# An attention and expert-FFN layer on eight cores: score stacks as two fp32r parts on 32-row quadrants, key spread right behind the rope, FFN tiles in halves among the first maxima

### What does this kernel compute?

```python
def attn(xn, Wq, Wk, Wv, Wo):                # D = 8, 32 query heads, 8 key/value heads
    Q = apply_rope((xn @ Wq.T).reshape(b, s, 32, 8), cos, sin)
    K = apply_rope((xn @ Wk.T).reshape(b, s, 8, 8), cos, sin)
    V = (xn @ Wv.T).reshape(b, s, 8, 8)
    K, V = repeat(K, 4, axis=2), repeat(V, 4, axis=2)
    probs = softmax(einsum('bqhd,bkhd->bhqk', Q, K) / sqrt(8), axis=-1)
    return einsum('bhqk,bkhd->bqhd', probs, V).reshape(b, s, 256) @ Wo.T

def ffn(xn, router_w, sg, su, sd, w_gate, w_up, w_down):   # shared 256 wide, 8 experts of 128, top 2
    shared = silu(xn @ sg) * (xn @ su) @ sd
    combine = top2(softmax(xn @ router_w))
    y = (silu(xn @ w_gate[e]) * (xn @ w_up[e])) @ w_down[e]       # for each expert e
    return shared + sum_e(combine[:, e] * y[e])

xn = layernorm(x)                            # x: 2 x 1024 x 256, float32
out = x + attn(xn, ...) + ffn(xn, ...)
```

### What does the change do?

The stacks have two fp32r parts in place of three bf16 ones: 24 rows and 2 for the maxima, so that four key heads stand on the four 32-row quadrants and there are two sets (`QUADS`) instead of four. The first set serves groups 0 to 3 and is spread on TensorE, by a matrix that GpSimd now writes; the second comes from memory in four loads of queries and eight of keys. Maxima are split in two parts instead of three and turned in fp32r. The query spread follows the key projection directly, then the values, then the key spread. The plain FFN tiles no longer stand ahead of the maxima: gate and up are separate half tiles, one before each of the 12 first maxima (tiles 0 and 1 plain fp32, 2 to 5 fp32r), and the other four tiles go into the steps, one to a group. The free conditions of the ring's first banks follow the new order.

```diff
+QUADS = 2
+IN_QUAD = KV // QUADS
+SQ = P // IN_QUAD
+MR = 2
+QPART = (0, 0, 1)
+KPART = (1, 0, 0)
 NP = len(QPART)
 SR = NP * D
-MR = 3
-SH = P // 2
-PAIRS = KV // 2
 ROWS_USED = MR + SR
...
+PLAIN = 2
+
+LOGIT_BANK, Q_BANK, V_BANK, K_BANK = 0, 1, 1, COLLECT
 TURN_BANK = [2, 3, 4, 5]
 Q_SPREAD = [2, 3, 4, 5]
-K_SPREAD = [0, 1, 6, 7]
-PLAIN = 2
-PLAIN_BANK = [1, 2]
+K_SPREAD = [6, 7, 2, 3]
...
+def place_of(v):
+
+    return v // 4, v // 2 % 2, v % 2
+
+
+def group(v, e):
+
+    quad, _, h = place_of(v)
+    return quad * IN_QUAD + h * 2 + e
...
-    jobs = []
-    ffn = PLAIN
+    jobs = [("half", 0)]
     for m in range(LEAD):
         jobs.append(("max", m))
         if m == UNITS + 1:
             jobs.append(("turn", 0))
         if m == 2:
             jobs.append(("comb", 0))
-        if m % 2 == 1 and ffn < FT:
-            jobs.append(("ffn", ffn))
-            ffn += 1
...
+    ffn = LEAD // 2
...
-        if i % KT == KT // 2 and ffn < FT:
-            jobs.append(("ffn", ffn))
+        if i % KT == KT // 2 - 1 and ffn < FT:
+            jobs += [("half", 2 * ffn), ("half", 2 * ffn + 1)]
...
+        q_stacks = nc.dram_tensor("q_stacks", (P, NP, 2, OWN), F32).ap()
+        k_stacks = nc.dram_tensor("k_stacks", (P, NP, 2, CW), F32).ap()
...
-        parts = sb("parts", [P, 2, 3, BLK], BF16)
-        q_stack = sb("q_stack", [P, PAIRS, 2, 2, OWN], BF16)
-        k_stack = sb("k_stack", [P, PAIRS, S], BF16)
+        parts = sb("parts", [P, 2, 2, BLK], F32R)
+        q_stack = sb("q_stack", [P, QUADS, 2, 2, OWN], F32R)
+        k_stack = sb("k_stack", [P, QUADS, S], F32R)
+        spread = sb("spread", [P, 2, 2, 2, P], F32R)
...
-        neg_parts = sb("neg_parts", [P, 2, ROWS // 2, 2, SH], BF16)
+        neg_parts = sb("neg_parts", [P, 2, ROWS // 2, P], F32R)
...
-            elif place == PLAIN_BANK[1]:
-                eng.wait_ge(gu_kept, PLAIN)
-            elif place in Q_SPREAD[2:]:
+            elif place < 2:
+                eng.wait_ge(v_kept, place + 1)
+            elif place < 4:
+                eng.wait_ge(k1_kept, 1)
+            elif place < 6:
                 eng.wait_ge(q1_kept, 1)
-            elif place in K_SPREAD[2:]:
-                eng.wait_ge(k1_kept, 1)
+            else:
+                eng.wait_ge(k0_kept, 1)
...
+            def load_q():
+                for e in range(IN_QUAD):
+                    to = q_stack[e * SQ + MR:e * SQ + ROWS_USED, 1, :, :, :].bitcast(F32)
+                    sp.dma_start(to.rearrange("r t a s -> r (t a) s"), rows_of(q_stacks, IN_QUAD + e)).then_inc(q_in, 16)
+
+            def load_k():
                 for half in range(2):
-                    for e in range(2):
-                        to = k_stack[e * SH + MR:e * SH + ROWS_USED, p, half * BLK:(half + 1) * BLK]
+                    for e in range(IN_QUAD):
+                        to = k_stack[e * SQ + MR:e * SQ + ROWS_USED, 1, half * BLK:(half + 1) * BLK].bitcast(F32)
                         sp.dma_start(to.rearrange("r (c s) -> r c s", s=CW),
-                                     rows_of(k_stacks, 2 * p + e, half * BLK // CW, (half + 1) * BLK // CW)
-                                     ).then_inc(k_in[p][half], 16)
-
-            for part in range(3):
-                store_parts(0, part)
-            for part in range(3):
-                store_parts(1, part)
-            sp.wait_ge(filled, 3)
-            sp.wait_ge(q_filled, 1)
-            sp.wait_ge(stored[0], 16 * 3)
-            load_q(1)
-            sp.wait_ge(stored[1], 16 * 3)
-            load_k(1)
-
+                                     rows_of(k_stacks, IN_QUAD + e)[:, half * BLK // CW:(half + 1) * BLK // CW, :]
+                                     ).then_inc(k_in[half], 16)
...
+            pool.memset(spread[:, :, :, :, :].bitcast(F32), 0.0).then_inc(spread_zero, 1)
             pool.memset(v_aug[:, :, :, :], 1.0).then_inc(filled, 1)
-            pool.memset(neg_parts[:, :, :, :, :].bitcast(F32), 0.0).then_inc(filled, 1)
-            pool.memset(k_stack[:, 1:PAIRS, :].bitcast(F32), TWO_ONES).then_inc(filled, 1)
+            pool.wait_ge(spread_zero, 1)
+            pool.wait_ge(marks_in, 16)
+
+            def spread_ones(r, part, b):
+
+                js = [j for j in range(NP) if (QPART, KPART)[r][j] == part]
+                to = spread[:, r, part, b, :].rearrange("p (e c) -> p e c", e=IN_QUAD)[:, :, MR:ROWS_USED]
+                to = to.rearrange("p e (d j b) -> p e d j b", d=HALF, j=NP)[:, :, :, js[0]:js[-1] + 1, b]
+                ones = rep[:, 0:IN_QUAD * HALF].rearrange("p (e d) -> p e d", e=IN_QUAD)
+                pool.tensor_copy(to, ones.unsqueeze(3).to_broadcast((P, IN_QUAD, HALF, len(js)))).then_inc(spread_set, 1)
+
+            for r in range(2):
+                for part in range(2):
+                    for b in range(2):
+                        spread_ones(r, part, b)
+            pool.memset(neg_parts[:, :, :, :].bitcast(F32), 0.0).then_inc(filled, 1)
+            pool.memset(q_stack[:, 1, :, :, :].bitcast(F32), 0.0).then_inc(filled, 1)
+            pool.memset(k_stack[:, 1, :].bitcast(F32), 1.0).then_inc(filled, 1)
...
+                link(pool.tensor_copy(own[:, :, :, 0], neg_max[:, h, :, :]))
+                pool.tensor_tensor(own[:, :, :, 1], neg_max[:, h, :, :], own[:, :, :, 0].bitcast(F32), ALU.subtract
+                                   ).then_inc(neg_split, 1)
...
+            def first_high():
+                act.wait_ge(rope_sum, 1)
+                act.activation(parts[:, 0, 0, :], rope_a[:, 0, :], ACT.Copy).then_inc(high_part, 1)
...
+            keep_spread(q_spread, Q_SPREAD[0], q_stack[:, 0, 0, :, :], q0_kept)
+            keep_spread(q_spread, Q_SPREAD[2], q_stack[:, 0, 1, :, :], q1_kept)
+            act.activation(x_high[:, :, :], xnT[:, :, 0:OWN], ACT.Copy).then_inc(x_rounded, 1)
             act.wait_ge(vr_ready, 2)
             keep_values(V_BANK, OT, NT, KV * D)
+            keep_spread(k_spread, K_SPREAD[0], k_stack[:, 0, 0:BLK].rearrange("p (c s) -> p c s", c=2), k0_kept,
+                        bias=edge)
+            for m in range(PLAIN, PLAIN + 2):
+                round_weights(m)
...
+                if kind == "half" and n % 2:
+                    keep_gate_up(n // 2)
+                    if PLAIN + 2 + 2 * (n // 2) < FT:
+                        for m in range(PLAIN + 2 + 2 * (n // 2), PLAIN + 4 + 2 * (n // 2)):
+                            round_weights(m)
...
+            def low(r):
+                dve.wait_ge(high_part, r + 1)
+                nc.vector.tensor_tensor(parts[:, r, 1, :], rope_a[:, r, :], parts[:, r, 0, :].bitcast(F32), ALU.subtract
+                                        ).then_inc(low_part, 1)
...
             rope(0)
             top_of_logits()
-            first_rest(0)
+            low(0)
             rope(1)
-            third_part(0)
+            second_high()
+            low(1)
             invert_sum()
-            first_part()
-            first_rest(1)
-            second_part()
-            third_part(1)
+            dve.wait_ge(marks_in, 16)
             keep_spread()
...
             def spread_part(r, part):
 
-                if part == 0:
-                    pe.wait_ge(spread_in, 16)
-                pe.wait_ge([part1, part2, part3][part], r + 1)
+                pe.wait_ge((high_part, low_part)[part], r + 1)
                 for b in range(2):
                     for c in range(CHUNKS):
                         rows = slice(c * KV * HALF, (c + 1) * KV * HALF)
-                        last = nc.tensor.matmul(pb((Q_SPREAD, K_SPREAD)[r][c])[:, 0:CW], spread_w[rows, r, part, b, :],
+                        last = nc.tensor.matmul(pb((Q_SPREAD, K_SPREAD)[r][c])[:, 0:CW], spread[rows, r, part, b, :],
                                                 parts[rows, r, part, b * CW:(b + 1) * CW],
-                                                start=(part == 0 and b == 0), stop=(part == 2 and b == 1))
-                if part == 2:
+                                                start=(part == 0 and b == 0), stop=(part == 1 and b == 1))
+                if part == 1:
                     last.then_inc((q_spread, k_spread)[r], 1)
...
             project_k()
+            pe.wait_ge(spread_set, 8)
+            for part in range(2):
+                spread_part(0, part)
+            pe.wait_ge(qk_read, 2)
             for t in range(OT, NT):
                 values(t)
-            pe.wait_ge(qk_read, 2)
-            gate_up_plain(0)
-            for part in range(3):
-                spread_part(0, part)
+            pe.wait_ge(qk_read, 4)
             pe.wait_ge(q0_kept, 1)
-            gate_up_plain(1)
-            pe.wait_ge(qk_read, 4)
-            pe.wait_ge(v_kept, 2)
-            pe.wait_ge(gu_kept, 1)
-            for part in range(3):
+            for part in range(2):
                 spread_part(1, part)
...
+                    rows = slice(quadrant(v, e), quadrant(v, e) + ROWS_USED)
                     free_bank(pe, ("max", m), e)
```

(128 more changed lines are left out.)

260 lines of the change are left out of this document (101 added, 159 removed).

### What does the profiler show before the change?

How to read it: one execution, slowest core, us unless ns; L and a number is a source line. 1 busy time by engine, 2 the same in 40 slices (tenths; PEclk the granted TensorE clock), 3 DMA queues, 4 the chain that set the end, 5 groups by cost and what they waited for, 6 DMA issues and landing times.

```text
span 149.6 us, 2926 instructions; the slowest of 8 cores (142.3 to 149.6 us)
## 1 busy us (share of the span) xinstructions
PE 130.9 (88%) x1134; PEld 62.6 (42%) x1134; DVE 106.0 (71%) x157; ACT 96.2 (64%) x145; POOL 66.5 (44%) x105
## 2 busy tenths in 40 slices
PE   6854789967997879989989999999989999999992
PEld 2243638935584723423522322322323322323991
DVE  5438728512899689589669979989989986371562
ACT  3033650153964577789698898889988989996000
POOL 8100000845661992892894591760896922000000
PEclk9999555579999999999999999999999999999999
DMA  5899991740009990001001001001201001011102
GB/s 87 105 308 330 316 340 57 246 105 0 0 4 338 197 360 21 4 0 37 0 4 35 0 4 35 0 0 39 70 0 39 0 0 37 4 35 53 41 16 70
DMA packets 9741, 12.49 MB, mean 83 GB/s; under 512 B 1136, under 2 KB 7040, under 8 KB 9472
## 3 DMA queue, kind: packets, MB, share of 16 engines
q1 hardware_dynamic: 9296, 11.84, 26.0%
q10 hardware_dynamic: 432, 0.47, 1.4%
HBM read 9.41 MB, written 2.89 MB: 82 GB/s over the span
## 4 chain that ended last, share of the span: by engine, by line
PE 60%; ACT 18%; issue 7%; DMA 7%; DVE 5%; SPq 1%; ACTq 1%; POOL 1%
PE psum L955 17%; ACT probs L587 10%; PE psum L904 9%; PE psum L928 9%; DMA res<-x 7%; PE psum L940 6%; PE psum L978 5%; PE psum L861 4%; PE psum L832 4%; DVE unit_max L733 3%; ACT q_stack L579 3%; PE psum L819 2%; PE psum L797 2%; ACT gu L554 1%; ACT gate L553 1%
## 5 line engine op out<-in xcount | busy, mean ns | idle before, releaser
L733 DVE TENSOR_REDUCE unit_max<-psum 128x2 f32<-128x1024 f32 (+1 forms) x75 | 76.3, 1062 | 11.1 <-PE psum L904 10.7
L587 ACT ACTIVATE probs<-psum 128x1024 f32<-128x1024 f32 (+1 forms) x73 | 64.2, 922 | 7.2 <-PE psum L928 6.4
L955 PE MATMUL psum<-probs,v_aug 128*32 128x256 f32 x512 | 40.7, 391 | 0.5 <-ACT probs L587 0.3
L904 PE MATMUL psum<-k_stack,q_stack 51*128 51x512 bf16 x128 | 29.4, 380 | 4.7 <-ACT probs L587 3.5
L928 PE MATMUL psum<-q_stack,k_stack 51*128 51x512 bf16 x128 | 25.2, 386 | 0.2
L955 PEld LDWEIGHTS psum<-probs,v_aug 128*32 128x32 f32 x512 | 10.1, 108 | 18.1 <-issue 14.2
L928 PEld LDWEIGHTS psum<-q_stack,k_stack 51*128 51x128 bf16 x128 | 6.3, 92 | 25.5 <-issue 14.4
L904 PEld LDWEIGHTS psum<-k_stack,q_stack 51*128 51x128 bf16 x128 | 8.8, 94 | 15.8 <-ACT probs L587 11.8
L425 POOL CAST neg_parts<-neg_max 128x8 bf16<-128x8 f32 x8 | 1.7, 218 | 28.7 <-DVE neg_max L740 28.7
L409 POOL TENSOR_TENSOR w_gu_low<-gu,w_gu_high 128x512 fp32r<-128x512 f32 x8 | 10.0, 1282 | 2.8 <-ACT w_gu_high L558 2.8
L553 ACT ACTIVATE gate<-psum 128x256 f32<-128x256 f32 x10 | 3.8, 383 | 10.5 <-PE psum L940 7.4
(11 more groups left out here) (100 smaller groups left out, 162.0 us busy)
## 6 DMA issues: line engine op xcount, KB each, us to landing
gu<-wgu SPq DMA_DIRECT2D x10, 256.0 KB, 8.6
w_dn<-wdn SPq DMA_DIRECT2D x1, 1280.0 KB, 6.6
res<-x SPq DMA_DIRECT2D x4, 256.0 KB, 8.8
xn<-weights_by_expert SPq DMA_DIRECT2D x1, 1024.0 KB, 5.3
heads_out<-heads SPq DMA_DIRECT2D x8, 128.0 KB, 1.7
q_stack<-q_stacks SPq DMA_DIRECT2D x6, 96.0 KB, 3.8
k_stack<-k_stacks SPq DMA_DIRECT2D x12, 48.0 KB, 3.3
spread_all<-spread SPq DMA_DIRECT2D x1, 384.5 KB, 7.5
```

Source lines behind the costliest of these rows:

```text
L587: act.activation(probs[:, i % PSLOTS, part * BLK:(part + n) * BLK], psum[:, bank:bank + n, :].rearrange("p b n -> p (b n)"), ACT.Exp, scal ...
L733: nc.vector.tensor_reduce(unit_max[:, g % 2, a * OT + qt, part:part + n, kh], psum[:, bank:bank + n, :], AX.X, ALU.max).then_inc(max_done, 1)
L904: last = nc.tensor.matmul(pb((PLACE["max", m] + e) % RING), q_stack[rows, p, t, a, qt * P:(qt + 1) * P], k_stack[rows, p, kh * BLK:(kh + 1 ...
L955: last = nc.tensor.matmul(pb(COLLECT)[h * VW:(h + 1) * VW, 0:OWN], v_aug[:, v // 2 * 2 + e, kt, :], probs[:, i % PSLOTS, h * OWN:(h + 1) * ...
```

### How long did it take before?

| | |
|---|---|
| time, median of 3 | 147.81 us (147.72 to 148.37) |
| the profiled execution, span of its slowest core (core 3) | 149.6 us |
| the other cores' spans in it | 142.3 to 145.1 us |
| TensorE busy | 130.9 us (88%) |
| VectorE busy | 106.0 us (71%) |
| ScalarE busy | 96.2 us (64%) |
| GpSimd busy | 66.5 us (44%) |
| bytes moved by DMA | 12.49 MB |

### What was predicted before the run?

It took the chain of waits, TensorE working alone, to bound the head, and nearly full TensorE and VectorE the steps. Sum: -6.0 + 2.8 = -3.2 us, so 144.6 us, between 140.8 and 149.5 us.

### Did it help?

The edit cost 30.0% of the run time.

The changed kernel took 193.27 us in the median of 5 runs (191.36 to 205.5), beside 148.37 us for the kernel before in the same comparison (147.72 to 150.52). The ratio is 1.300, with a 95% interval of 1.292 to 1.307; it compares only runs in which no core or die fell behind the rest. The slowest core takes 45 us more.

What follows compares the result with a forecast made beforehand.

Steps and rivals of the forecast that it cites:

- The head wins 6 us: Ahead of the first maxima: plain tiles, 5.5 us, and some 0.5 us of splitting and spreading go; -6.0 us.
- The forecast of 31.5 us for the first maxima: End of the head: first maxima start near 31.5 us, about 6 us earlier, values projection still ahead at half clock.
- The plain halves among the first maxima cost little: Lead of 12 maxima: VectorE sets the pace, plain halves replace two fp32r tiles, so this costs little.
- Two FFN tiles moved into the steps cost 2.8 us: Steps: two fp32r tiles of 1.64 us move in, TensorE has hardly any slack; 2.8 of 3.3 us lost.
- The pairs keep their 0.32 us in fp32r: Steps: score and maxima pairs, 0.32 us each, keep their pace in fp32r on 32 rows.
- strongest risk: Steps: fp32r weights or narrow tiles stretch 116 pairs by 0.07 us each, 8 us, about 152 us; slower given 0.18.
- The turns are about even: Turn of the maxima: a wider type but two GpSimd steps fewer, about even.

### Why was the prediction wrong?

The prediction was 144.6 us, 3.2 us less than before; measured were 193.27, and the sign was wrong too.

**The main cause is TensorE's granted clock, which the sum took for full throughout the steps.** The changed kernel runs some 70 us of its steps, on every core, at half clock, 1.2 GHz. Two things make that together, and on the typical core neither did it alone. GpSimd's weighing of the experts came to stand ahead of the fifth group's maxima, TensorE idled 5.8 us, and the clock fell in the idle. And the score and maxima matmuls, in fp32r on 26 rows of the array, then did not bring it back, though TensorE was busy 10.00 of every 10 us. On the typical core (the middle of the eight) the four combinations took:

| | fp32r stacks | bf16 stacks |
|---|---|---|
| with the 5.8 to 6.0 us of idle | 184.4 us (the changed kernel) | 156.2 us |
| weighing moved, no such idle | 156.1 us | 148.9 us |

The idle costs 7.3 us with bf16 stacks (156.2 - 148.9) and 28.3 us with fp32r (184.4 - 156.1). These are single executions, but in all runs of the four kernels the middle core lay at 183.6 to 186.4, 156.2 to 156.5, 154.4 to 156.3 and 147.8 to 148.9 us. The difference of 21 us is the half clock that doesn't end. It agrees with the traces: a group of eight steps, from one turn of the maxima to the next, takes 17.3 us at half clock and 11.2 to 11.4 at full, and there are about four of them. No FFN tile is left in these groups, and the clock came back only behind the last pair of scores. That dense work was missing is shown by a run that added it: 24 fp32r matmuls on all 128 rows, put right behind the idle, gave the clock back within the burst on all eight cores, and the typical core took 163.8 us instead of 184.4. An idle of 8.7 us put at the same place into the kernel before, whose pairs are bf16 on 51 rows, cost 9.2 us on the typical core, and the clock was back 4 to 6 us after work resumed. The Trainium skill, TensorE: Matmul & The Clock Gate, section "What's actually happening", says that the throttled clock is the default and that activity releases it. The dense burst and the fall in the idle agree; the 70 us of narrow fp32r work do not show such a release, though the profile calls the engine fully busy in them; here the measurement decides.

The typical core's 39.8 us are made up so: 4.3 for order, halves and quadrants (148.9 - 144.6), 7.2 for fp32r without the idle (156.1 - 148.9), 28.3 for the idle with its half clock. The first two are less sure than their sum, as the bf16 runs start TensorE's work up to 1.8 us later on some cores (below). All eight cores of the changed kernel also fall at 46 to 50 us, behind small idles; six are back within about 4 us, two only at 70 and 73. Core 4, the slowest, is one of these two. How many such cores turn up differs from run to run: with the weighing moved, four runs took 159.8 to 187.5 us.

The steps of the prediction, one by one:

- **The head wins 6 us: right for the work taken out, too large for the start.** Between TensorE's first transposition and its first maxima the middle core takes 15.8 us instead of 21.4. But the first maxima start at 27.2 us instead of 31.2, 4.0 us earlier and not 6, because the first transposition came at 11.5 us instead of 9.8. At least 1.2 us of that is the change's own: a VectorE instruction of the first layer norm lasts as long as GpSimd's memsets, 1.92 us instead of 0.41 on every core, as the change moved these memsets from ahead of it to beside it (seen in the traces, not tried by a run). The forecast of 31.5 us for the first maxima was read from the slowest core, the only one at half clock up to 31 us, whose first maxima stood at 37.4 us; the other seven had them at 30.1 to 32.8.
- **The plain halves among the first maxima cost little: under-sized.** From the first maxima to the first turn of the maxima it took 13.9 us instead of 11.7 (13.5 with bf16 stacks), so that by the first turn the middle core had 1.9 us left of the gain, and 0.3 in the run with bf16 stacks and no idle.
- **Two FFN tiles moved into the steps cost 2.8 us: under-sized.** With bf16 stacks and no idle a group of eight steps with a tile took 12.6 to 12.8 us, one without 10.5, so 2.2 us a tile and 4.4 for two. This alone eats what was left of the gain of the head.
- **The pairs keep their 0.32 us in fp32r: wrong.** They take 0.43 us at full clock. With bf16 stacks they take 0.32 to 0.34 us on the same 26 rows, so it is the type and not the quadrants. The loss per pair, 0.11 us, was larger than the 0.07 us that the prediction named as its strongest risk, but over 116 pairs, 12.8 us, fp32r without the idle cost 7.2 us, the low clock of the middle cores near 50 us included, probably since a part of it fell into waits that were there anyway: a group at full clock grew from 10.5 or 10.7 us to 11.2 or 11.4.
- **The turns are about even: right for their work, wrong for their wait.** Four turn matmuls take 0.60 us instead of 0.38, and GpSimd's chain lost two operations. But GpSimd's place in the chain was not looked at: the sum moved the FFN tiles and put nothing down for what waits for the last of them, 5.8 us of idle and the clock behind it. This is the step that failed first; from the code alone one could read that the weighing waits for all tiles and stands ahead of a split on which TensorE waits.

What stays open is whether the type alone or the type with few rows is to blame in these pairs: whether 51 rows of fp32r would hold the clock was not tried. That these steps can also lose the full clock with hardly any idle was seen on two cores of kernels without the wait, which fell at 74 and 82 us while TensorE was busy 0.94 us or more of every microsecond ahead; what set off these falls isn't known. And with bf16 stacks one core of eight stayed at half clock for 41 us behind the idle, so the type makes the long stretch the rule and not the only case.

### What carries over to other kernels?

Fewer rows in the array are no saving of time when the moving columns stay the same: a bf16 pair took about 0.32 us on 51 rows and 0.32 to 0.34 on 26. With fp32r such pairs cost the clock besides: look at the granted clock of every core before and after a change of type or tile, not only at the busy share. When work is moved later in one engine's order, follow every engine with a fixed order that waits for its result, and what stands behind that wait. If the clock has fallen in light work, a short dense stretch on the full array can pay for itself: 5 us of extra matmuls saved 20.6. And read the price of a head from a typical core, not only from the slowest, whose half clock may be its own.

### What was not expected of the hardware?

- TensorE at 100% busy and half clock for 70 us, on all eight cores, with fp32r matmuls of 26 rows between values matmuls of 32 columns, and back at full clock in the values matmuls alone, 2 to 3 us after the start of the last pair. With the weighing moved, seven of eight cores went through the same last groups, from 110 us on, at full clock, so both levels can last with this work.
- The rises inside FFN tiles: two cores with the weighing moved regained the full clock in a tile at 70 us, one only in the fourth tile after its fall, at 113 us. So the same tile, about 2.9 us at half clock, ended the low stretch on some cores and not on others; in the burst of 5 us it ended on all eight profiled cores.
- A pair of fp32r matmuls of 26 rows and 512 columns takes 0.43 us where bf16 takes 0.32 to 0.34, and its weight loads 0.18 us each instead of 0.09.
- A VectorE instruction that lasts until GpSimd's memsets are done: 3.12 us for one of 2 elements a row that takes 0.17 us elsewhere.
